# A quarter of a dense product moved from before the scatter to between its second and third quarter

### What is the reference?

```python
h = silu(x1n @ W_up.T) @ W_down.T
sim = einsum('pbthn,hkpn->pbthk', (h @ W_q.T), keys)
# the best 8 sums of two keys name 8 experts of 2048 for each head
sc, indices = ...
z = einsum('btd,bthkd->bthk', h, down_embed[indices])
z = silu(z * softmax(sc))
out = einsum('bthk,bthkd->btd', z, up_embed[indices])
x = x1 + tanh(g_ffn) * out
```

### Which lines change?

In turns that have all of Ct, Fw and A, TensorE issues `dense(3)` after `scatter(1)` instead of after `dense(2)`, and ScalarE issues its copy `z_copy(3)` after `coef_copy(1)` instead of after `z_copy(2)`. `keep_x1()` stays where it was. Nothing is added or left out.

```diff
@@ ScalarE
                 if Fw:
                     z_copy(2)
-                if Fw and Ct:
+                if Fw and Ct and not A:
                     z_copy(3)
-                    if B:
-                        keep_x1()
+                if Fw and Ct and B:
+                    keep_x1()
...
                 if Ct:
                     coef_copy(0)
                     coef_copy(1)
+                if Fw and Ct and A:
+                    z_copy(3)
+                if Ct:
                     coef_copy(2)
                 if Ct:
                     coef_copy(3)
@@ TensorE
                 if Fw:
                     dense(2)
-                if Fw and Ct:
+                if Fw and Ct and not A:
                     dense(3)
...
                 if Ct:
                     scatter(0)
                     scatter(1)
+                if Fw and Ct and A:
+                    dense(3)
+                if Ct:
                     scatter(2)
-                if Ct:
                     scatter(3)
```

### Where does the old version spend its time?

One profiled execution on the slowest core, in us unless ns is written; L12 is line 12 of the kernel. 1 busy time (PEld: TensorE's weight loads), 2 busy tenths in 40 slices (PEclk: granted clock), 3 DMA queues, 4 the chain that ended last, 5 costly groups with the idle time before them and its releaser, 6 DMA issues.

```text
span 1153.1 us, 48007 instructions
## 1 busy us (share of the span) xinstructions
PE 1105.1 (96%) x19164; PEld 1006.3 (87%) x19164; DVE 983.3 (85%) x4212; ACT 765.1 (66%) x2582; POOL 330.8 (29%) x151
## 2 busy tenths in 40 slices
PE   6988999999999999999999999999999999999868
PEld 4777999899999989999998989988999999999857
DVE  3589988898888889888888988888988888898882
ACT  4774777666777766677766667766668776666411
POOL 4131233323223332322333222333232233322210
PEclk9997999999999999999999999999999999999988
DMA  8053665564556566545656644646644665654590
GB/s 220 25 128 102 160 160 117 131 160 126 120 151 159 111 138 153 124 131 148 159 100 148 147 118 131 160 94 154 153 121 129 153 137 111 160 141 125 129 212 11
DMA packets 304949, 154.53 MB, mean 134 GB/s; under 512 B 282736, under 2 KB 295896, under 8 KB 296536
## 3 DMA queue, kind: packets, MB, share of 16 engines
q1 hardware_dynamic: 304727, 151.47, 54.4%
HBM read 79.62 MB, written 4.72 MB: 73 GB/s over the span
## 4 chain that ended last, share of the span: by engine, by line
PE 90%; DVE 4%; issue 2%; DMA 2%; SPq 1%; ACT 1%; DVEq 0%
PE bank L1387 19%; PE bank L1111 13%; PE bank L1090 12%; PE bank L1124 10%; PE bank L1157 9%; PE bank L1244 5%; PE bank L1165 3%; PE bank L1207 3%; PE bank L1219 3%; PE bank L1145 2%; PE bank L1181 2%; PE bank L1258 2%; PE bank L1234 1%; PE bank L1140 1%; PE bank L1223 1%
## 5 line engine op out<-in xcount | busy, mean ns | idle before, releaser
L1387 PE MATMUL bank<-ue,coef 128*128 128x256 f32 x1024 | 234.9, 384 | 1.4 <-ACT coef L449 1.4
L1387 PEld LDWEIGHTS bank<-ue,coef 128*128 128x128 f32 x1024 | 192.5, 193 | 28.3 <-ACT coef L449 1.6
L386 POOL TENSOR_TENSOR rstd<-veps,minus_half 128x1 f32<-128x1 f32 x32 | 66.1, 2067 | 445.1 <-DVE veps L865 445.1
L376 POOL TENSOR_TENSOR zll<-zl 128x2048 bf16<-128x2048 f32 x32 | 115.2, 3600 | 201.4 <-DVE r_h L843 201.3
L1111 PE MATMUL bank<-uc,hot_r 128*128 128x32 bf16 x5952 | 156.7, 177 | 13.1 <-issue 12.4
L1111 PEld LDWEIGHTS bank<-uc,hot_r 128*128 128x128 bf16 x5952 | 153.1, 96 | 18.0 <-issue 14.7
L1090 PEld LDWEIGHTS bank<-z,hot_rT 128*128 128x128 bf16 x1984 | 151.2, 96 | 14.9 <-issue 14.2
L1090 PE MATMUL bank<-z,hot_rT 128*128 128x32 bf16 x1984 | 156.4, 177 | 4.0 <-DVE picked L708 2.4
L708 DVE TENSOR_TENSOR picked<-bank,hot_c 64x256 f32<-64x256 f32 x256 | 108.1, 422 | 57.9 <-PE bank L1090 46.8
L487 ACT ACTIVATE P<-bank,smax 128x64 f32<-128x64 f32 x512 | 151.8, 350 | 6.7 <-DVE smax L736 5.7
L1090 PE MATMUL bank<-zl,hot_rT 128*128 128x32 bf16 x1984 | 155.9, 176 | 0.0
(11 more groups left out here) (162 smaller groups left out, 2161.7 us busy)
## 6 DMA issues: line engine op xcount, KB each, us to landing
hot_rT<-expert_rows SPq DMA_DIRECT2D x62, 1024.0 KB, 6.4
xt<-in_x SPq DMA_DIRECT2D x32, 128.0 KB, 2.5
out<-x1k SPq DMA_DIRECT2D x32, 128.0 KB, 2.2
ct<-in_ctx SPq DMA_DIRECT2D x32, 64.0 KB, 2.5
ue<-in_L_ffn_up_embed SPq DMA_DIRECT2D x1, 2048.0 KB, 13.3
z<-in_L_ffn_W_up SPq DMA_DIRECT2D x1, 1024.0 KB, 7.8
expert_rows<-r_h SPq DMA_DIRECT2D x64, 8.0 KB, 1.8
WupT<-expert_rows SPq DMA_DIRECT2D x1, 1024.0 KB, 4.7
```

Source lines behind the costliest of these rows:

```text
L376: nc.gpsimd.tensor_tensor(zll[:, zs, :, :], zl[:, zs, :, :], top_half(zl[:, zs, :, :]), ALU.subtract).then_inc(S["zll_ok"], 1)
L386: nc.gpsimd.tensor_tensor(rstd[:, :], veps[:, :], minus_half[:, :], ALU.pow).then_inc(S["rstd_ok"], 1)
L1387: last = mm(bG0[:, 0:DM], coef[:, c, :, :].rearrange("r h q -> r (h q)"), ue[:, c, :], start=(c == 0), stop=(c == C - 1))
```

### What were the times without the change?

| what | before |
| --- | --- |
| time, median of 3 runs | 1151.59 us (1151.01 to 1154.07) |
| time of the profiled execution | 1154.9 us |
| its span | 1153.1 us |
| TensorE (PE) busy | 1105.1 us (96%) |
| VectorE (DVE) busy | 983.3 us (85%) |
| ScalarE (ACT) busy | 765.1 us (66%) |
| granted TensorE clock, mean | 0.984 |
| PE's share of the chain that ended last | 90% |
| dense product, line 1157: matmul instructions, mean of one | 1024, 275 ns |
| scatter, line 1111 (hot_r): matmul instructions, mean of one | 5952, 177 ns |
| copy of a quarter of coefficients by ACT, line 449 | 597 ns |
| one part of uc by DVE, line 729, half of it | 685 ns |

### Faster or slower?

Change in run time: +1.8%.

The kernel became slower: 1173.14 us, median of 6 runs (1172.69 to 1174.70), against 1152.83 us for the kernel before (6 runs, 1150.67 to 1155.57). The ratio is 1.0181, 95% interval 1.0163 to 1.0198; that is 20.3 us more. The span of the profiled execution grew from 1153.1 to 1171.1 us.

The account below looks back on a forecast made before the run. The prediction took TensorE, 96% busy, to bound the kernel. To 1151.6 us it added 19 us of waits for uc and took off 6 us of recovered gaps: 1164.6, about 1165 us, range 1156 to 1172.

Parts of the forecast that it names:

- TensorE is at the scatter only just after uc is ready; with a quarter less in front it must wait.: In front of the scatter: uc ends at 919.50, TensorE comes at 919.77; without the quarter at about 918.88, so it waits.
- The quarter is paid in full in its new place, since nothing waited there.: Between second and third scatter: the moved quarter costs its full 0.89 us, as no wait for a coefficient copy stood there.
- Those 0.27 us between the end of uc and the scatter are all the slack there is.: In front of the scatter: TensorE arrives 0.27 us after VectorE ends uc, and has no more slack than that.
- Each turn loses 0.65 us (0.62 us until uc is done and 0.03 us for the semaphore), 29 turns 19 us.: Wait for uc in front of the scatter: each of 29 turns with all three tiles gets 0.65 us longer, 19 us in all.
- Something comes back, half of the 12.4 us of gaps inside the scatter: 6 us.: Inside the scatter: 13 gaps without a semaphore, taken for the instruction stream falling behind; half of 12.4 us, 6 us, recovered.

### Why the prediction had the right wait and too little of it

The main cause of the 20.3 us: TensorE reaches the scatter before VectorE has finished the last part of the slot coefficients (uc). It pauses 0.84 us there in each of 28 turns and 0.54 us in the first one. With uc shortened by one of its three parts and TensorE's work unchanged, the pause is gone and the new order costs 2.1 us instead of 20.3.

- **TensorE is at the scatter only just after uc is ready; with a quarter less in front it must wait.** The wait is right. The moved quarter takes 0.89 us, and from its release by TensorE to the end of uc VectorE still needs 11.94 us. With only half of the quarter moved the pause was 0.41 us, in 1163.12 us. But TensorE didn't come just after uc was ready: it was already held by it.
- **The quarter is paid in full in its new place, since nothing waited there.** Right, and a little more: it takes 0.99 us between two quarters of the scatter where it took 0.89 us in front. Without any wait for uc the new order was 0.08 us a turn slower. The changed order of ScalarE's copies alone did nothing that shows: 1151.93 us, ratio 1.0000 (0.9982 to 1.0019).
- **Those 0.27 us between the end of uc and the scatter are all the slack there is.** This is the step that failed: there was no slack. The scatter starts 12.15 us after TensorE ends the attention scores, which release VectorE, in the kernel before, with half of the quarter moved and in the kernel after alike, 0.21 us after the recorded end of uc each time. With uc early (its third part left out) and nothing else changed it starts after 12.03 us, and the kernel before went from 1152.9 to 1142.27 us. So TensorE was held by 0.12 us a turn where the prediction saw it go on with no wait. The 0.27 us were 0.21 us in which the signal was delivered, and 0.06 us by which the chain, which puts the scatter at 919.77, has it later than its recorded start at 919.71.
- **Each turn loses 0.65 us (0.62 us until uc is done and 0.03 us for the semaphore), 29 turns 19 us.** Too small, as it takes that slack off. Measured in its place: the wait grew by the whole moved quarter, 0.89 us (from 0.12 to 1.01 us), and the split costs 0.08 us, together 0.97 us; the turn grew by 0.98 us (33.59 to 34.57). In 28 turns that is 27.4 us, and the first, with its shorter pause, adds about 0.8 us (0.54 us, 0.16 us of lost overlap with the record before, 0.08 us for the split): 28.2 us.
- **Something comes back, half of the 12.4 us of gaps inside the scatter: 6 us.** The size was near: 8.2 us in the two profiles, of which up to 1.7 us are a dip of the clock that only the profile before has. The reason isn't shown, so the size is luck as far as the runs tell. I took a wait in front and slow matmuls in the middle for what lets the instruction stream catch up. The excess over undisturbed turns was 8.5 us in the kernel before (about 6.8 us without the dip) and 5.0 us with only ScalarE's order changed, where TensorE is held by 0.12 us in both; 3.4 us with half of the quarter moved; 0.3 us in the kernel after, with the longest wait; and with uc early, so with no wait, 1.2 us in the old order and 3.1 us in the new. The gaps are thus largest where TensorE is let go just in time. That a TensorE released early keeps instructions in hand which bridge a late refill would fit the last two, but was only argued, and each figure is from one profile.

Summed with the measured terms: 1152.8 + 28.2 - 8.2 = 1172.8 us, against 1173.14 us measured. The range ended at 1172 us because its middle carried a wait of 0.65 us a turn.

On these 0.21 us of delivery, the Trainium skill (Perfetto Trace Analysis, "Summary: the profiler window per engine type") says that the propagation of a semaphore lies outside of the recorded window of a VectorE instruction. The traces agree: in the kernel after VectorE's record ends at 864.67 us, and TensorE, idle since 864.03, starts at 864.87.

On the gaps, the Trainium skill (Runtime: NRT & Kernel Launch, "Instruction fetch mechanics") says that instructions are streamed in blocks of 16 KiB, one while the other is worked off, and that this is mostly hidden. In the profile of the kernel after, one of the two instruction queues agrees on the size, 2.51 MB in 153 packets, 16.4 KB each; the other has 0.56 MB in 69 packets, 8.1 KB each. That the gaps inside the scatter are such refills no run here shows.

### What carries over to other kernels?

Work that stands between the signal an engine gives and the answer it waits for is cover, even where the profile shows no wait: add up both sides from the common signal before moving anything out, with the delivery of the answer on one side (here 11.94 + 0.21 = 12.15 us by way of VectorE) and recorded starts on the other (12.03 us of TensorE's own work). Here nothing was left as slack. A sign of it in the profile before was that the scatter started 0.21 us after the end of uc in nearly every full turn: a start that keeps a fixed distance from its producer is a wait, even with no idle time in front. A change that moves work from in front of a wait to a place where the engine never waited gains nothing there and pays for the wait that it uncovers. When an arrival is just in time, try making the producer earlier by itself: the profile before showed no wait for uc, and yet 1.4 us less on VectorE was worth 10.6 us, of which the hidden wait explains some 3 us and the rest is open.

### What did the runs show of the hardware that I had not expected?

- From the recorded end of VectorE's last instruction of uc to the start of the waiting matmul it takes 0.21 us: in the kernel before (885.92 to 886.13), in the kernel after (864.67 to 864.87) and with half of the quarter moved (886.85 + 4.22 = 891.07 to 891.28).
- In a running stream the first scatter matmul starts 0.16 us before the record of the last dense matmul ends (874.89 against 875.05 us, with uc early). So a wait of up to 0.16 us leaves no idle time in the profile, and a pause reads 0.16 us too short. The first 96 matmuls of the scatter take 2.55 us from their own start with a pause of 0.84 us in front and with none.
- Two separate pauses of TensorE have the same label, "issue": the one in front of the first scatter matmul, which is a wait for uc, and gaps within a quarter, for which no semaphore of the program stands. Position (before the first, or after 117 of a run of 192) and regularity told them apart, not the label.
